# Table decode by predicated copies, both downs ahead of the out-projections, ranks summed on TensorE

## The diff under test

Part 0 of gate/up is decoded as before. Parts 1 and 2 and two of the six tiles of the down table are first filled with value 0 by ScalarE, which then writes byte masks of index + 1 - k, cut off below 0, into a ring of six; VectorE overwrites the places where index is k or more, by a predicated copy of value k from PSUM, for k from 1 to 15. The other four tiles of the down table stay with TensorE (two PSUM banks for three, a ring of five masks for three). The k and kv work of the attention moves ahead of the copies. All eight tiles' downs run before both halves' out-projections, the transposes of the first half after them. At the end TensorE sums the shared output and four ranks of a tile by identity matmuls in PSUM, VectorE adds the pair of the other two, and adds each quarter to x itself, where GpSimd added three.

```diff
         qe_sb = A[:, 6144:8192].rearrange("p (c n) -> p c n", c=DC)
+        tmask = A[:, 8192:8192 + RING * DC * P].bitcast(U8).rearrange("p (b n) -> p b n", b=RING)
...
         GU = [(f, hf) for f in range(FT) for hf in range(NH)]
-        WD_BANKS = FT * D // 512
+        WD_BANKS = 2
+        WD_TILES = WD_BANKS * 512 // D
+        PARTS = ([(wgu0[:, :, :, lo:hi].rearrange("p g c o -> p (g c) o"), gu_idx[:, :, :, lo:hi].rearrange("p g c o -> p (g c) o"))
+                  for lo, hi in CUT[1:]] + [(wd0[:, WD_TILES:FT], didx[:, WD_TILES:FT])])
...
         BETWEEN = [
-            {8: (None,), 9: (None,), 10: (None,), 11: (None,), 12: (None,), 13: (None,), 14: (None,), 15: (None,)},
-            {1: (None,), 2: (None,), 3: (None,), 4: (None,), 5: (None,), 6: (None,), 7: (None,), 8: (None,)},
-            {3: (0,), 6: (1,), 8: (2,), 11: (3,), 14: (4,)},
+            {k: (None,) for k in range(9, LUT)},
+            {1: (None,), 2: (None,), 3: (None,), 4: (None,), 9: (0,), 12: (1,), 15: (2,)},
+            {3: (3,), 7: (4,), 11: (5,), 15: (6,)},
+            {5: (7,), 10: (8,), 15: (9,)},
         ]
+        STEPS = LUT - 1
+        AHEAD = 11
+        STEPS_PER_GU = 3
+        def tmask_of(m):
+            w = PARTS[m // STEPS][0].shape
+            return tmask[:, m % RING, 0:w[1] * w[2]].rearrange("p (g o) -> p g o", g=w[1])
...
+            pool.iota(steps[:], pattern=[[-1, LUT]], base=1, channel_multiplier=0,
+                      allow_small_or_imprecise_dtypes=True).then_inc(s_steps, 1)
...
             turns(pool, body)
-            for i in range(QUARTERS - 1):
-                ts = slice(2 * i, 2 * i + 2)
-                pool.wait_ge(s_mul, i + 1)
-                pool.tensor_tensor(x_sb[:, ts], x_sb[:, ts], parts[:, ts, 0], ALU.add).then_inc(s_res, 1)
...
                 act.copy(xT[:, 1, half[hf]], ps[:, 2 * hf + 1]).then_inc(s_xTb, 1)
-            for lo, hi in CUT[1:]:
-                for g in range(2):
-                    act.wait_ge(s_gidx[g], 16)
-                    act.copy(bidx[:, g, :, lo:hi], gu_idx[:, g, :, lo:hi]).then_inc(s_bidx, 1)
             act.wait_ge(s_didx, 32)
-            act.copy(bdidx, didx.rearrange("p f o -> p (f o)")).then_inc(s_bidx, 1)
+            act.copy(bdidx, didx[:, 0:WD_TILES].rearrange("p f o -> p (f o)")).then_inc(s_bidx, 1)
+            def above(m):
+                n, k = m // STEPS, m % STEPS + 1
+                acc, idx = PARTS[n]
+                if k == 1:
+                    act.activation(acc, idx, ACT.Identity, bias=lut[:, 0:1], scale=0.0)
+                if m >= RING:
+                    act.wait_ge(s_tused, m - RING + 1)
+                act.activation(tmask_of(m), idx, ACT.Relu, bias=steps[:, k:k + 1]).then_inc(s_tmask, 1)
...
                 act.activation(relu[:, c, half[hf]], ps[:, 4 + i % 4], ACT.Relu).then_inc(s_e, 1)
+            act.wait_ge(s_lut, 16)
+            act.wait_ge(s_steps, 1)
+            for g in range(2):
+                act.wait_ge(s_gidx[g], 16)
+            for m in range(AHEAD):
+                above(m)
             act.wait_ge(s_dused, LUT)
-            act.copy(wd0.rearrange("p f o -> p (f o)"), ps[:, 0:WD_BANKS].rearrange("p b n -> p (b n)")).then_inc(s_wd, 1)
+            act.copy(wd0[:, 0:WD_TILES].rearrange("p f o -> p (f o)"),
+                     ps[:, 0:WD_BANKS].rearrange("p b n -> p (b n)")).then_inc(s_wd, 1)
+            for m in range(AHEAD, STEPS):
+                above(m)
+            left = iter(range(STEPS, len(PARTS) * STEPS))
...
                 act.activation(silu0[0:m, j % 2], ps[0:m, 2 * (j % 2)], ACT.Silu).then_inc(s_sg, 1)
+                if j > 0:
+                    for n in islice(left, STEPS_PER_GU):
+                        above(n)
+            assert next(left, None) is None
...
             for i in range(NT // 2):
-                if stage and i == NT // 2 - 1:
-                    root(0)
...
                 return
+            root(0)
...
             pe.wait_ge(s_wout, 16)
+            pe.wait_ge(s_dec, 4)
+            for t in range(NT):
+                for f in range(FT):
+                    m = fsize(f)
+                    mm = pe.matmul(ps[:, 4 + t // 2, t % 2 * D:(t % 2 + 1) * D], h0[0:m, f, t * P:(t + 1) * P],
+                                   wd0[0:m, f], start=f == 0, stop=f == FT - 1)
+                if t % 2:
+                    mm.then_inc(s_d, 1)
             for hf in range(NH):
-                tiles = range(hf * TH, (hf + 1) * TH)
-                for t in tiles:
-                    for f in range(FT):
-                        m = fsize(f)
-                        mm = pe.matmul(ps[:, 4 + t // 2, t % 2 * D:(t % 2 + 1) * D], h0[0:m, f, t * P:(t + 1) * P],
-                                       wd0[0:m, f], start=f == 0, stop=f == FT - 1)
-                    if t % 2:
-                        mm.then_inc(s_d, 1)
-                if stage and hf == 1:
-                    transposes(lambda t: rows[:, t, 0], s_xn1, range(TH))
                 pe.wait_ge(s_att, DC * (hf + 1))
-                for t in tiles:
+                for t in range(hf * TH, (hf + 1) * TH):
...
                         mm.then_inc(s_o, 1)
+            if stage:
+                transposes(lambda t: rows[:, t, 0], s_xn1, range(TH))
...
                 if k == 0:
-                    dve.wait_ge(s_bidx, 5)
-                if k >= 3:
-                    dve.wait_ge(s_dused, k - 2)
-                dve.tensor_scalar(dmask[:, k % 3], bdidx, float(k), None, ALU.is_equal).then_inc(s_dmask, 1)
+                    dve.wait_ge(s_bidx, 1)
+                if k >= DRING:
+                    dve.wait_ge(s_dused, k - DRING + 1)
+                dve.tensor_scalar(dmask[:, k % DRING], bdidx, float(k), None, ALU.is_equal).then_inc(s_dmask, 1)
...
-                if n == 0:
-                    link(dve.tensor_copy(idx, gu_idx[:, :, :, lo:hi].rearrange("p g c o -> p (g c) o")))
-                else:
-                    dve.wait_ge(s_bidx, 2 * n)
-                    dve.wait_ge(s_dec, n)
+                link(dve.tensor_copy(idx, gu_idx[:, :, :, lo:hi].rearrange("p g c o -> p (g c) o")))
...
                 dve.wait_ge(s_gidx[g], 16)
-            for n, between in enumerate(BETWEEN):
-                look_up(n, between)
+            def overwrite(n, between):
+                acc = PARTS[n][0]
+                for k in range(1, LUT):
+                    m = n * STEPS + k - 1
+                    dve.wait_ge(s_tmask, m + 1)
+                    dve.copy_predicated(acc, tmask_of(m), ps[:, 7, k:k + 1].unsqueeze(1).broadcast_to(
+                        (P, acc.shape[1], acc.shape[2]))).then_inc(s_tused, 1)
+                    dve.wait_ge(s_tused, m + 1)
+                    if k == LUT - 1:
+                        dve.sem_inc(s_dec)
+                    for j in between.get(k, ()):
+                        mask_down() if j is None else inner(j)
+            look_up(0, BETWEEN[0])
...
+            for c in range(DC):
+                dve.wait_ge(s_e, (c + 1) * NH)
+                link(phi(k_sb, kv_sb, c))
+                mask_down()
+                times_k(c)
+                mask_down()
+            mask_down()
+            dve.wait_ge(s_kv, DC * NH)
+            link(dve.tensor_copy(ps[:, 7, 0:LUT], lut[:]))
+            for n in range(len(PARTS)):
+                overwrite(n, BETWEEN[n + 1])
...
             dve.wait_ge(s_keep, 1)
-            inners = iter(range(sum(len(b) for b in BETWEEN) - LUT, len(GU)))
-            link(phi(k_sb, kv_sb, 0))
-            times_k(0)
-            inner(next(inners))
-            link(phi(k_sb, kv_sb, 1))
-            times_k(1)
-            for c in range(DC):
-                dve.wait_ge(s_kv, (c + 1) * NH)
-                inner(next(inners))
-                dve.tensor_tensor_scan(k_sb[:, c], keep, k_sb[:, c], 0.0, ALU.mult, ALU.add)
-                inner(next(inners))
-                dve.tensor_tensor_scan(kv_sb[:, c], keep, kv_sb[:, c], 0.0, ALU.mult, ALU.add)
-                inner(next(inners))
-                phi(q_sb, qe_sb, c).then_inc(s_scan, 1)
-            assert next(inners, None) is None
+            dve.tensor_tensor_scan(k_sb[:, 0], keep, k_sb[:, 0], 0.0, ALU.mult, ALU.add)
+            inner(10)
+            dve.tensor_tensor_scan(kv_sb[:, 0], keep, kv_sb[:, 0], 0.0, ALU.mult, ALU.add)
+            inner(11)
+            phi(q_sb, qe_sb, 0).then_inc(s_scan, 1)
+            dve.tensor_tensor_scan(k_sb[:, 1], keep, k_sb[:, 1], 0.0, ALU.mult, ALU.add)
+            dve.tensor_tensor_scan(kv_sb[:, 1], keep, kv_sb[:, 1], 0.0, ALU.mult, ALU.add)
+            phi(q_sb, qe_sb, 1).then_inc(s_scan, 1)
...
             moments(x1_ready, tiles_of[0])
+            gated(2)
+            gated(3)
...
             link(dve.memset(best[:, :, TOPK:], -1.0))
-            gated(2)
-            gated(3)
...
                 dve.wait_ge(s_gate1, i + 1)
```

(45 more changed lines are left out.)

## What the kernel has to compute

```python
def _ghost_linear(x, idx, lut):
    return jnp.einsum('bsh,oh->bso', x, lut[idx])
...
gate, up = _ghost_linear(x, gate_idx, lut), _ghost_linear(x, up_idx, lut)
return _ghost_linear(jax.nn.silu(gate) * up, down_idx, lut)
...
k_cumsum = jnp.cumsum(k, axis=2)
out = q * jnp.cumsum(k * v, axis=2) / (q * k_cumsum + EPS)
return out.transpose(0, 2, 1, 3).reshape(b, l, d) @ W_out.T * HD ** (-0.5)
...
x = x + s * _silu(ffn0(xn))
...
y = jnp.zeros_like(x).at[st].add(gathered)      # 6 expert outputs a token
x = x + s * _silu(y + shared(xn))
```

## The kernel as it stood

| what | value |
|---|---|
| time, median of 3 | 475.52 us (475.23 to 477.07) |
| the profiled execution's own time, and its span | 477.7 us, 475.9 us |
| busy: TensorE, VectorE, ScalarE, GpSimd | 402.4, 272.7, 146.9, 208.1 us |
| chain by engine | PE 52%, DVE 24%, POOL 9%, issue 8%, DMA 4% |
| first scatter to the slots | 176.05 us |
| first, second and last landing of tiles that the sums wait for | 446.01, 448.34, 452.86 us |
| granted TensorE clock, 443 to 453 and 453 to 476 us | 0.50, 0.50 |

### One profiled run, no edit

One profiled execution on the slowest core, in us unless ns is written; L12 is line 12 of the kernel. 1 busy time (PEld: TensorE's weight loads), 2 busy tenths in 40 slices (PEclk: granted clock), 3 DMA queues, 4 the chain that ended last, 5 costly groups with the idle time before them and its releaser, 6 DMA issues.

```text
span 475.9 us, 8942 instructions
## 1 busy us (share of the span) xinstructions
PE 402.4 (85%) x1974; PEld 284.3 (60%) x1975; DVE 272.7 (57%) x687; ACT 146.9 (31%) x295; POOL 208.1 (44%) x216
## 2 busy tenths in 40 slices
PE   0999985999899989699979999999999999994000
PEld 0544332433477546347868988998889888983000
DVE  4999999999896798812113333333323333330395
ACT  1870011111104664410213433443444333432010
POOL 8999930002540217777703434343443444434031
PEclk9999999799999999899989999999999999998555
DMA  7999999000301002322235997899789977801881
GB/s 256 349 331 337 351 405 284 10 0 1 121 0 45 17 11 94 108 97 83 88 107 169 270 281 241 283 320 281 260 253 299 270 234 252 261 18 47 269 282 66
DMA packets 51548, 88.65 MB, mean 186 GB/s; under 512 B 6604, under 2 KB 30916, under 8 KB 51520
## 3 DMA queue, kind: packets, MB, share of 16 engines
q1 hardware_dynamic: 45520, 76.78, 51.3%
q0 software_dynamic: 5856, 11.54, 7.1%
q10 hardware_dynamic: 144, 0.01, 0.0%
HBM read 56.75 MB, written 35.73 MB: 194 GB/s over the span
## 4 chain that ended last, share of the span: by engine, by line
PE 52%; DVE 24%; POOL 9%; issue 8%; DMA 4%; POOLq 1%; ACT 1%; SPq 0%; DVEq 0%; ACTq 0%
PE ps L885 20%; DVE W L983 10%; POOL slots L499 8%; PE ps L903 8%; PE ps L904 7%; PE ps L734 5%; PE ps L758 5%; PE ps L797 4%; DVE R L982 3%; DMA R<-parts 2%; PE ps L768 1%; DVE R L1246 1%; DVE A L1248 1%; DVE R L962 1%; DMA x_sb<-in_x 1%
## 5 line engine op out<-in xcount | busy, mean ns | idle before, releaser
L513 POOL DMA_INDIRECT parts<-H,target x79 | 76.0, 962 | 122.3 <-ACT H L678 82.9
L885 PE MATMUL ps<-A,ring 128*112 128x128 f32 (+3 forms) x768 | 102.1, 290 | 1.5 <-issue 1.4
L885 PEld LDWEIGHTS ps<-A,ring 128*112 128x112 f32 (+1 forms) x768 | 97.3, 184 | 8.2 <-issue 6.9
L1218 DVE TENSOR_TENSOR H<-ps,L 64x128 f32<-64x128 f32 (+1 forms) x64 | 19.8, 309 | 116.1 <-ACT L L667 115.8
L499 POOL DMA_INDIRECT slots<-R,addr_u x48 | 48.0, 999 | 32.1 <-issue 32.1
L477 POOL TENSOR_SCALAR R<-ident_b,lut_p 128x128 bf16<-128x128 bf16 x48 | 55.8, 1181 | 0.1
L983 DVE SCALAR_TENSOR_TENSOR W<-R,lut,W 128x1024 f32<-128x1024 bf16 (+1 forms) x45 | 53.7, 1193 | 0.0
L678 ACT ACTIVATE H<-ps,weight 128x256 f32<-128x256 f32 (+1 forms) x79 | 35.7, 471 | 55.1 <-PE ps L904 54.3
L734 PE MATMUL ps<-xT,W 128*128 128x512 f32 (+1 forms) x96 | 45.3, 629 | 8.4 <-DVE H L951 6.8
L903 PE MATMUL ps<-ring,L 112*128 112x256 f32 (+1 forms) x158 | 48.6, 389 | 0.3 <-DVE L L1221 0.3
L904 PE MATMUL ps<-ring,H 128*128 128x256 f32 (+1 forms) x158 | 47.1, 379 | 0.0
(11 more groups left out here) (156 smaller groups left out, 518.6 us busy)
## 6 DMA issues: line engine op xcount, KB each, us to landing
ring<-in_wgu SPq DMA_DIRECT2D x32, 704.0 KB, 4.6
slots<-zeros SPq DMA_DIRECT2D x1, 12384.0 KB, 47.3
A<-slots SPq DMA_DIRECT2D x64, 129.0 KB, 3.1
ring<-in_wda SPq DMA_DIRECT2D x32, 224.0 KB, 4.8
parts<-zeros SPq DMA_DIRECT2D x1, 6144.0 KB, 60.5
R<-parts SPq DMA_DIRECT2D x8, 768.0 KB, 10.1
ring<-in_wdc SPq DMA_DIRECT2D x32, 128.0 KB, 5.3
parts<-H,target POOLq DMA_INDIRECT x79, 4.9
```

Source lines behind the costliest of these rows:

```text
L513: pool.indirect_dma_start(out=parts_d, in_=ye[0:m, u, e, j], out_offset=bass.IndirectOffsetOnAxis(ap=target[0:m, u, e, j:j + 1], axis=0), ...
L885: mm = pe.matmul(out, rgu[u][:, e, c, lo:lo + m], xeT[:, b, e, c, 0:n], start=c == 0, stop=c == DC - 1)
```

## Measured

Change in run time: +3.0%.

The changed kernel took 490.0 us (median of four runs, 489.54 to 491.19) against 475.54 us for the kernel before: 1.0301 times as long, 95% interval 1.0273 to 1.033.

| point | before, us | after, us | difference |
|---|---|---|---|
| downs begin | 124.31 | 125.91 | +1.6 |
| last down ends (before: one out-projection lies inside) | 151.69 | 149.84 | -1.9 |
| first logits read by VectorE | 157.94 | 174.02 | +16.1 |
| first scatter to the slots | 176.05 | 194.10 | +18.1 |
| first expert matmul | 245.76 | 264.32 | +18.6 |

What follows compares the result with a forecast made beforehand. Up to the second layer's routing, one chain through VectorE and TensorE was taken as the bound. Decode gains 9 us, order loses 8, end gains 2: together about 3 us, 472.5 us, between 465 and 481.

Steps and rivals of the forecast that it cites:

- 9 us gained by the decode: Table decode on VectorE, with masks moved to ScalarE: downs released near 115 us instead of 124, 9 us gained.
- 8 lost by the order: Both downs ahead of both out-projections: work that ran under the second down lies open, some 8 us longer.
- 2 gained at the end: Final sums on TensorE, about 2.2 us per tile at full clock, clock rising after two tiles: 2 us gained.
- the copies run at the multiply-add's rate: Predicated copies on VectorE, which no row prices: estimated 1.2, 0.9 and 0.7 us for the three widths.
- ScalarE keeps up except in the last part: ScalarE makes masks at about 1.0, 0.75 and 0.6 us, fast enough for VectorE's copies except in the last part.
- The exception: Last part of the decode: three masks are queued behind each silu on ScalarE; no separate time given.
- a way to be wrong: Decode: copies stall on masks, about 481 us; one of two cases named for ending slower, chance of slower 0.25.
- the chain behind both downs: Behind the first out-projection: two gatings, last quotient, second out-projection, two gatings, normalisation, transposes; some 8 us longer.
- The rival, half clock throughout: End: TensorE stays at half clock, 8 tiles at 4.3 us against 15 us of VectorE work; about 481 us, slower 0.25.

## Afterwards

### Why the prediction was wrong

The forecast was 472.5 us, faster; the change took 490.0 us against 475.54, 14.5 us slower. The main cause: in layer 0 TensorE runs dry in two places that the change makes, and goes on at its lower clock behind each. One is the last part of the decode, whose masks stand behind the silus on ScalarE: with four masks behind each silu instead of three the kernel took 480.83 us, 9.2 us less. The other is the chain that the new order lays open behind both downs: put alone into the kernel before, the order made it 16.7 us slower. With four masks, and the last quotient moved ahead of the first gatings, the kernel took 477.47 us, 12.5 us less than with the change as it stood.

The forecast added up 9 us gained by the decode, 8 lost by the order and 2 gained at the end. By the traces the downs began 1.6 us later instead of 9 earlier, the way from there to the first scatter was 16.4 us longer instead of 8, and the end gained 4.5 us instead of 2.

- **Predicted: the copies run at the multiply-add's rate, 1.2, 0.9 and 0.7 us.** Right in the rate: 1.30, 0.94 and 0.73 us. But the multiply-add's own rows before have 1.32 and 0.95 us, not 1.2 and 0.9; the smaller figures put up to 2.5 us too much into the gain. The masks were put at 1.0, 0.75 and 0.6 us and took 1.14, 0.88 and 0.71. The Trainium skill, page "ScalarE: Activation LUTs", section "What ACT_TABLE_LOAD costs", gives about (N + 335)/1.2 ns for an activation with its bias read per partition: an estimate by it of 1.13, 0.87 and 0.71 us, and this trace agrees.
- **Predicted: ScalarE keeps up except in the last part, and VectorE releases the downs near 115 us.** This step failed. The exception was named and given no time in the sum; as a way to be wrong it was priced, at about 481 us, 8.5 above the sum, and that price was near: with four masks behind each silu the kernel took 9.2 us less. A mask is as short as a copy, but ScalarE takes its work in order: three masks behind a silu, which waits for a gate/up matmul, which waits for a product, which stands behind copies that wait for those masks. VectorE waited 7.5 us for masks, TensorE idled, and its last two gate/up tiles took 5.32 and 5.95 us instead of 3.69, at granted clocks of 0.68 and 0.61. The downs began at 125.91 us, later than before (124.31). With four masks they began at 118.19 us; the slower copies account for most of what is then still missing to 115 (15 times 0.17 us is 2.6 us).
- **Predicted: the chain behind both downs costs 8 us.** Its links were the right ones, and the three gaps on TensorE measured 8.4 us together. This step failed in what the sum left out: the clock that falls with the gaps. The second out-projection, 5.3 us after the first, ran at a granted clock of 0.58 (6.41 us against 3.46), transposes at 0.53 (1.92 us against 1.02) and logits at 0.50 (3.65 us against 1.75), together 5.7 us. Behind them VectorE waited 2.0 us in the routing for a factor from ScalarE, which follows TensorE's next matmuls, slow at first too; with the old order put back that wait was gone. Moving the last quotient ahead of the first gatings shortened the first gap to 1.4 us, let the second out-projection run at full clock and gave 4.5 us.
- **The parts do not add up.** With the old order put back, the changed kernel took 485.47 us, so there the order costs only 4.5 us, not 16.7. The new decode puts the attention's scans and quotients behind itself; under the old order the first out-projection waits 8.1 us for them, under the new one the second half's downs cover that. Each part alone costs more than what it adds to the other: under the old order the new decode, too, cost 14.3 us (485.47 against 471.19 with the end alone).
- **Predicted: the end gains 2 us, with the clock rising after two tiles.** Right in kind; alone in the kernel before it gained 4.2 us (471.19 us). TensorE takes most of the sums off VectorE at 2.2 us a tile, and the clock was at 1.00 from the third tile on. The rival, half clock throughout, did not come.
- **The clock.** The Trainium skill, page "TensorE: Matmul & The Clock Gate", Part 1, says that TensorE's default state is throttled and activity releases it. These traces agree: logits at 0.50 behind the gaps, 1.00 in the 23.92 us of unbroken downs.

Open: the kernel with both edits still lacks 6.3 us against the end's gain alone (477.47 against 471.19). Its trace, of an execution 2.0 us above its median, shows 3.9 us of gaps before transposes and logits, logits at the lower clock, and downs that began at a lowered clock; no run took these away. Four masks with the old order were not run, so whether the new order is of any use beside a decode that no longer waits is not shown.

### What to carry to other kernels

When work moves to a helper engine, its rate is not enough: look at what stands ahead of it in that engine's queue, and whether that waits, by way of others, for the work itself. When matmuls are regrouped, follow what ran beneath the second group before; if the chain is laid open, price its gaps and, beside them, its matmuls at the lower clock: here the gaps cost 8.4 us and the clock 5.7 us more. And time each part of a compound change alone and beside the others: here the end gained 4.2 us alone, while the order cost 16.7 us alone and 4.5 us beside the new decode.

### What the runs showed of the hardware

A predicated copy into f32, with a byte mask and its value broadcast from PSUM, took 1.30, 0.94 and 0.73 us at 1024, 704 and 512 columns: no faster than a multiply-add of the same width (1.31 us at 1024), so what it took off VectorE is the mask, which another engine writes. And behind a gap of 5.3 us the 16 matmuls of the second out-projection ran at a granted clock of 0.58 (0.59 with the order alone, 0.71 with four masks), behind one of 1.45 us, with the last quotient moved ahead, at 1.00.
